# Two more slots for h, and new orders and fillers in a macaron mixture-of-experts kernel

### Which function is being tuned?

```
x = x + 0.5 * ffn(layernorm(x))          # first expert stage
x = x + attention(layernorm(x)) @ Wo + bo  # 16 query heads, one key/value head, causal
x = x + 0.5 * ffn(layernorm(x))          # second expert stage, same weights

ffn(x): p = softmax(x @ gate.T); the 8 best of 32 experts, normed weights
        experts 5..8 are moved onto one of the first 4 where their similarity is >= 0.5
        y = sum over experts e of cw[:, e] * ((silu(x @ Wg_e.T) * (x @ Wu_e.T)) @ Wd_e.T)
# x is (4, 256, 256), 32 experts with 96 hidden columns each, all float32
```

### What was edited?

The ring of h slots grows from six to eight. All four lists of steps are put in a new order: on VectorE the later w_lo are spread between other steps and two of them (WL 16, WL 17) go to GpSimd; on GpSimd the attention constants come first, and wqvk_lo (WQ) before the pads and weighting 4. Fillers go from 49 to 45 in all and stand at other places. Three more units (5, 9, 12) take the hidden activation from tanh with one more VectorE product in each half, in place of silu.

```diff
--- before.py
+++ after.py
@@ -27,7 +27,7 @@
 CHUNK = KC * HC
 PARTS = 3
 CHUNKS = G * PARTS
-HR = 6
+HR = 8
 GU_BANKS = 3
 HB = 4
 QW = 64
@@ -69,36 +69,36 @@
 
 
 PE_STEPS = steps("""
-    XT 0, FL 0, XT 1, GU 0 0, RL 0, GU 0 1, GU 1 0, GU 1 1, R2a 0, GU 2 0, R2b 0 1, R2b 0 0, GU 2 1, GU 3 0, GU 3 1, GU 4 0,
-    FL 1, FL 2, GU 4 1, FL 3, TR 0, GU 5 0, GU 5 1, TR 1, DN 0, GU 6 0, TR 2, DN 1, GU 6 1, DN 2, TR 3, GU 7 0, DN 3, TR 4,
-    GU 7 1, GU 8 0, TR 5, DN 4, DN 5, TR 6, GU 8 1, GU 9 0, TR 7, GU 9 1, DN 6, TR 8, DN 7, GU 10 0, TR 9, GU 10 1, XT 2,
-    GU 11 0, QV 0, KT 0, GU 11 1, QT 1, QT 0, DN 8, DN 9, SC 0 0, TR 10, SC 0 1, DN 10, TR 11, PT 0 0, DN 11, PT 0 1, SC 0 2,
-    SC 0 3, FL 4, PV 0 0, PV 0 1, XT 3, PT 0 2, KT 1, FL 6, PT 0 3, SC 1 0, SC 1 1, SC 1 2, QV 1, FL 7, PV 0 2, PT 1 0, PV 0 3,
-    SC 1 3, PT 1 1, FL 10, PT 1 2, PV 1 0, PV 1 1, PT 1 3, FL 12, PV 1 2, PV 1 3, FL 13, AT 0, AT 1, OW 0, OW 1, FL 16, XT 4,
-    RL 1, GU 12 0, GU 12 1, R2a 1, GU 13 0, R2b 1 0, GU 13 1, FL 17, GU 14 0, GU 14 1, GU 15 0, GU 15 1, GU 16 0, TR 12, GU 16 1,
+    XT 0, FL 0, XT 1, GU 0 0, RL 0, GU 0 1, GU 1 0, FL 1, GU 1 1, R2a 0, R2b 0 1, R2b 0 0, GU 2 0, GU 2 1, GU 3 0, GU 3 1,
+    GU 4 0, FL 2, GU 4 1, TR 0, FL 3, GU 5 0, GU 5 1, TR 1, DN 0, GU 6 0, TR 2, DN 1, GU 6 1, DN 2, TR 3, GU 7 0, DN 3, TR 4,
+    GU 7 1, GU 8 0, TR 5, DN 4, DN 5, TR 6, GU 8 1, GU 9 0, TR 7, DN 6, GU 9 1, TR 8, DN 7, GU 10 0, TR 9, GU 10 1, XT 2,
+    GU 11 0, QV 0, GU 11 1, KT 0, DN 8, QT 1, QT 0, DN 9, SC 0 0, TR 10, SC 0 1, DN 10, TR 11, PT 0 0, DN 11, PT 0 1, SC 0 2,
+    SC 0 3, PV 0 0, FL 4, PV 0 1, XT 3, PT 0 2, KT 1, PT 0 3, FL 6, SC 1 0, SC 1 1, QV 1, SC 1 2, FL 7, PV 0 2, PT 1 0, SC 1 3,
+    PV 0 3, PT 1 1, PT 1 2, FL 10, PV 1 0, PV 1 1, PT 1 3, FL 12, PV 1 2, PV 1 3, AT 0, FL 13, AT 1, OW 0, OW 1, FL 16, FL 17,
+    XT 4, RL 1, GU 12 0, GU 12 1, R2a 1, GU 13 0, R2b 1 0, GU 13 1, GU 14 0, GU 14 1, GU 15 0, GU 15 1, GU 16 0, TR 12, GU 16 1,
     GU 17 0, TR 13, DN 12, GU 17 1, TR 14, DN 13, TR 15, DN 14, TR 16, DN 15, TR 17, DN 16, DN 17""")
 ACT_STEPS = steps("""
-    XT 0, GW, W 0, W 1, XT 1, W 2, RL 0, GU 0 0, GU 0 1, W 3, W 4, GU 1 0, GU 1 1, R2a 0, W 5, W 6, GU 2 0, GU 2 1, GU 3 0,
-    GU 3 1, W 7, GU 4 0, W 8, W 9, TR 0, GU 4 1, W 10, GU 5 0, W 11, TR 1, W 12, W 13, GU 5 1, TR 2, W 14, W 15, GU 6 0, GU 6 1,
-    TR 3, TR 4, GU 7 0, GU 7 1, W 16, WQ, TR 5, W 17, GU 8 0, TR 6, GU 8 1, TR 7, GU 9 0, GU 9 1, TR 8, GU 10 0, GU 10 1, XT 2,
-    GU 11 0, QV 0, GU 11 1, KT 0, TR 9, QT 1, QT 0, TR 10, SC 0 0, TR 11, SC 0 1, PT 0 0, PT 0 1, SC 0 2, SC 0 3, XT 3, KT 1,
-    PT 0 2, PT 0 3, SC 1 0, CM 0, SC 1 1, PT 1 0, SC 1 2, PT 1 1, SC 1 3, CM 1, PT 1 2, PT 1 3, AT 0, AT 1, XT 4, RL 1, GU 12 0,
-    R2a 1, GU 12 1, GU 13 0, GU 13 1, GU 14 0, GU 14 1, GU 15 0, GU 15 1, TR 12, GU 16 0, GU 16 1, GU 17 0, TR 13, GU 17 1,
+    XT 0, W 0, GW, W 1, XT 1, W 2, RL 0, GU 0 0, GU 0 1, W 3, W 4, GU 1 0, R2a 0, W 5, GU 1 1, W 6, GU 2 0, GU 2 1, W 7, GU 3 0,
+    W 8, W 9, GU 3 1, GU 4 0, GU 4 1, W 10, TR 0, W 11, GU 5 0, TR 1, W 12, W 13, GU 5 1, WQ, TR 2, GU 6 0, W 14, W 15, TR 3,
+    GU 6 1, GU 7 0, W 16, TR 4, GU 7 1, TR 5, GU 8 0, W 17, TR 6, GU 8 1, GU 9 0, TR 7, GU 9 1, TR 8, TR 9, GU 10 0, XT 2, QV 0,
+    GU 10 1, GU 11 0, KT 0, GU 11 1, QT 1, QT 0, TR 10, SC 0 0, TR 11, SC 0 1, PT 0 0, PT 0 1, SC 0 2, SC 0 3, XT 3, KT 1,
+    PT 0 2, PT 0 3, SC 1 0, SC 1 1, PT 1 0, SC 1 2, CM 0, PT 1 1, SC 1 3, PT 1 2, PT 1 3, CM 1, AT 0, AT 1, XT 4, RL 1, GU 12 0,
+    R2a 1, GU 12 1, GU 13 0, GU 13 1, GU 14 0, GU 14 1, GU 15 0, GU 15 1, GU 16 0, TR 12, GU 16 1, GU 17 0, TR 13, GU 17 1,
     TR 14, TR 15, TR 16, TR 17""")
 DVE_STEPS = steps("""
-    LNa 0, LNe 0, LNb 0, LNa 1, LNe 1, XT 0, LNb 1, WL 0, XT 1, WL 1, RL 0, R1a 0, R1b 0, WL 2, R1c 0, R1d 0, GU 0 0, GU 0 1,
-    R1e 0, R1f 0, WL 3, WL 4, GU 1 0, R2b 0 0, R2x 0 0, GU 1 1, R2b 0 1, GU 2 0, GU 2 1, R2x 0 1, GU 3 0, R2c 0, R2d 0, R2e 0,
-    R2f 0, R2g 0, GU 3 1, WL 8, WL 9, GU 4 0, TR 0, GU 4 1, GU 5 0, WL 11, TR 1, WL 12, TR 2, WL 14, GU 5 1, WL 15, TR 3, GU 6 0,
-    GU 6 1, TR 4, GU 7 0, TR 5, GU 7 1, WL 16, GU 8 0, TR 6, GU 8 1, WL 17, GU 9 0, TR 7, GU 9 1, TR 8, XA 0, LNa 2, LNe 2,
-    LNb 2, GU 10 0, XT 2, GU 10 1, GU 11 0, QV 0, TR 9, KT 0, SC 0 0, GU 11 1, TR 10, SC 0 1, TR 11, XA 1, LNa 3, SC 0 2, SC 0 3,
-    LNe 3, LNb 3, PV 0, XT 3, KT 1, SC 1 0, SC 1 1, SC 1 2, QV 1, PV 1, PT 1 0, SC 1 3, PT 1 1, PT 1 2, PT 1 3, NO 0, NO 1, OW,
-    LNa 4, LNb 4, XT 4, RL 1, LNe 4, R1a 1, R1b 1, R1c 1, R1d 1, R1e 1, R1f 1, GU 12 0, GU 12 1, GU 13 0, R2b 1 0, R2x 1 0,
-    GU 13 1, R2c 1, R2d 1, GU 14 0, GU 14 1, R2e 1, R2f 1, R2g 1, GU 15 0, GU 15 1, TR 12, GU 16 0, TR 13, GU 16 1, TR 14,
-    GU 17 0, GU 17 1, TR 15, TR 16, TR 17, XA 2""")
+    LNa 0, LNe 0, LNb 0, LNa 1, LNe 1, XT 0, LNb 1, WL 0, XT 1, WL 1, RL 0, R1a 0, R1b 0, R1c 0, R1d 0, WL 2, GU 0 0, R1e 0,
+    GU 0 1, WL 3, R1f 0, WL 4, R2b 0 0, GU 1 0, GU 1 1, R2x 0 0, GU 2 0, R2b 0 1, GU 2 1, R2x 0 1, R2c 0, R2d 0, GU 3 0, R2e 0,
+    R2f 0, R2g 0, WL 8, GU 3 1, GU 4 0, WL 9, TR 0, GU 4 1, WL 11, TR 1, GU 5 0, WL 12, GU 5 1, TR 2, WL 14, WL 15, TR 3, GU 6 0,
+    GU 6 1, TR 4, TR 5, GU 7 0, GU 7 1, TR 6, GU 8 0, GU 8 1, TR 7, GU 9 0, GU 9 1, TR 8, XA 0, LNa 2, LNe 2, LNb 2, XT 2,
+    GU 10 0, GU 10 1, GU 11 0, QV 0, TR 9, KT 0, SC 0 0, GU 11 1, TR 10, SC 0 1, TR 11, XA 1, LNa 3, SC 0 2, SC 0 3, LNe 3,
+    LNb 3, PV 0, XT 3, KT 1, SC 1 0, SC 1 1, QV 1, SC 1 2, PT 1 0, PV 1, SC 1 3, PT 1 1, PT 1 2, PT 1 3, NO 0, NO 1, OW, LNa 4,
+    LNb 4, XT 4, LNe 4, RL 1, R1a 1, R1b 1, R1c 1, R1d 1, R1e 1, R1f 1, GU 12 0, GU 12 1, R2b 1 0, R2x 1 0, GU 13 0, R2c 1,
+    GU 13 1, R2d 1, GU 14 0, GU 14 1, R2e 1, R2f 1, R2g 1, GU 15 0, GU 15 1, TR 12, GU 16 0, TR 13, GU 16 1, TR 14, GU 17 0,
+    TR 15, GU 17 1, TR 16, TR 17, XA 2""")
 POOL_STEPS = steps("""
-    LNp 0, LNp 1, ATC, GW, CONST, WL 5, WL 6, CW 0, CW 1, CW 2, CW 3, WL 7, PADS, CW 4, CW 5, WL 10, WL 13, CW 6, CW 7, CW 8, WQ,
-    CW 9, XA 0, LNp 2, CW 10, QV 0, CW 11, PT 0 0, PT 0 1, LNp 3, PT 0 2, CS 0, PT 0 3, QV 1, CM 0, CS 1, CM 1, LNp 4, CW 12,
-    CW 13, CW 14, CW 15, CW 16, CW 17""")
+    ATC, LNp 0, LNp 1, GW, CONST, WL 5, WL 6, CW 0, CW 1, CW 2, CW 3, WL 7, WQ, PADS, CW 4, WL 10, CW 5, WL 13, CW 6, CW 7,
+    WL 16, CW 8, WL 17, CW 9, LNp 2, CW 10, QV 0, CW 11, PT 0 0, PT 0 1, LNp 3, PT 0 2, XA 0, CS 0, PT 0 3, QV 1, CS 1, CM 0,
+    CM 1, LNp 4, CW 12, CW 13, CW 14, CW 15, CW 16, CW 17""")
 JOBS = ("XT", "RL", "R2a", "R2b", "QV", "KT", "QT", "SC", "PT", "PV", "AT")
 JOB_BANKS = 3
 
@@ -121,10 +121,10 @@
 FILL = {step: n for n, step in enumerate(s for s in PE_STEPS if s[0] in JOBS)}
 JOB = {step: n for n, step in enumerate(s for s in FILL if not takes_spare(s) and not joins_last(s))}
 COPY = {step: n for n, step in enumerate(s for s in ACT_STEPS if split_in_bank(s))}
-TANH_UNITS = [6, 10]
-
-
-FILLS = {0: 11, 1: 2, 2: 10, 3: 0, 4: 5, 6: 3, 7: 4, 10: 2, 12: 4, 13: 2, 16: 6, 17: 0}
+TANH_UNITS = [5, 6, 9, 10, 12]
+
+
+FILLS = {0: 12, 1: 0, 2: 9, 3: 1, 4: 4, 6: 3, 7: 3, 10: 1, 12: 4, 13: 2, 16: 3, 17: 3}
 FILLS_OF_ATTENTION, FILLS_AFTER_ATTENTION = 4, 14
 
 LOADS = [(0, 0), (0, 1), (1, 0), (1, 1), (0, 2), (2, 0), (2, 1), (1, 2), (3, 0), (3, 1), (2, 2), (4, 0), (4, 1), (3, 2), (5, 0), (5, 1), (4, 2), (5, 2)]
```

### What did one profiled run look like?

The page is one execution under the profiler, slowest core; times in us unless marked ns, Lnnn a source line. Parts: engine busy times, 40 slices in busy tenths (PEclk is TensorE's granted clock), DMA queues, the critical chain, the costliest instruction groups (busy, mean ns, idle before and its releaser), DMA issues.

```text
span 135.2 us, 2439 instructions; the slowest of 8 cores (134.6 to 135.2 us)
## 1 busy us (share of the span) xinstructions
PE 122.5 (91%) x882; PEld 99.2 (73%) x882; DVE 81.8 (60%) x190; ACT 68.2 (50%) x142; POOL 53.8 (40%) x70
## 2 busy tenths in 40 slices
PE   0399888999899999999999899999986999999992
PEld 0238565856799989898898787778735788888991
DVE  0645899899998637636622555386643788333331
ACT  3137795385686186341351997699311832443310
POOL 4331008529994994494130325163101000913300
DMA  5799999999810000000000000000000000000001
GB/s 86 161 336 306 308 343 281 286 379 357 220 66 0 0 5 2 0 0 0 7 0 0 0 0 5 0 0 5 5 0 0 0 2 0 0 7 0 0 0 39
DMA packets 3948, 10.84 MB, mean 80 GB/s; under 512 B 864, under 2 KB 1376, under 8 KB 3936
## 3 DMA queue, kind: packets, MB, share of 16 engines
q1 hardware_dynamic: 3936, 10.69, 26.1%
HBM read 10.55 MB, written 0.13 MB: 79 GB/s over the span
## 4 chain that ended last, share of the span: by engine, by line
PE 76%; DVE 13%; ACT 4%; issue 3%; DMA 2%; POOL 0%; DVEq 0%
PE gu L730 30%; PE dn L730 25%; PE job L730 9%; PE tr L823 6%; DVE w_lo L650 5%; PE job L887 3%; DMA x<-x_in 2%; PE job L770 1%; DVE h L664 1%; ACT L497 1%; ACT L468 1%; DVE cw L646 1%; ACT probs L497 1%; DVE stats L546 1%; PE job L865 1%
## 5 line engine op out<-in xcount | busy, mean ns | idle before, releaser
L294 POOL TENSOR_TENSOR h<-h,cw 128x512 f32<-128x512 f32 x18 | 23.6, 1327 | 33.4 <-DVE h L664 16.6
L730 PE MATMUL gu<-w_hi,xt_hi 128*128 128x512 f32 x72 | 30.2, 420 | 2.4 <-DVE h L664 2.3
L730 PE MATMUL gu<-w_lo,xt_hi 128*128 128x512 f32 x72 | 28.3, 393 | 0.0
L670 DVE TENSOR_TENSOR ht_lo<-tr,ht_hi 128x512 fp32r<-128x512 f32 x18 | 12.4, 690 | 20.0 <-ACT ht_hi L422 20.0
L730 PE MATMUL gu<-w_hi,xt_lo 128*128 128x512 f32 x72 | 22.5, 393 | 0.0
L422 ACT ACTIVATE ht_hi<-tr 128x512 fp32r<-128x512 f32 x18 | 10.8, 599 | 21.1 <-PE tr L823 21.1
L650 DVE TENSOR_TENSOR w_lo<-raw,w_hi 128x1024 fp32r<-128x1024 f32 x13 | 18.7, 1448 | 2.4 <-ACT w_hi L422 2.4
L422 ACT ACTIVATE w_hi<-raw 128x1024 fp32r<-128x1024 f32 x18 | 18.5, 1058 | 0.9 <-DMA raw<-weights 0.9
L730 PE MATMUL dn<-w_hi,ht_hi 128*128 128x256 f32 x72 | 18.8, 296 | 0.0
L730 PEld LDWEIGHTS gu<-w_hi,xt_hi 128*128 128x128 f32 x72 | 13.7, 190 | 5.9 <-DVE w_lo L650 1.9
L730 PE MATMUL dn<-w_lo,ht_hi 128*128 128x256 f32 x72 | 17.7, 278 | 0.0
(11 more groups left out here) (149 smaller groups left out, 184.8 us busy)
## 6 DMA issues: line engine op xcount, KB each, us to landing
raw<-weights SPq DMA_DIRECT2D x18, 512.0 KB, 14.4
raw_qvk<-qvk_w SPq DMA_DIRECT2D x1, 400.0 KB, 15.1
x<-x_in SPq DMA_DIRECT2D x2, 128.0 KB, 2.7
wo_sb<-wo SPq DMA_DIRECT2D x1, 256.0 KB, 15.7
bo_sb<-bo SPq DMA_DIRECT2D x1, 128.0 KB, 15.7
out_x<-x SPq DMA_DIRECT2D x1, 128.0 KB, 1.7
sim_bd<-sim SPq DMA_DIRECT2D x4, 4.0 KB, 6.6
gate_raw<-gate_t SPq DMA_DIRECT2D x1, 32.0 KB, 6.0
```

The source lines that it names most:

```text
L294: V.tensor_tensor(mine, mine, cw[:, t, :, None].to_broadcast([P, E, EF]), ALU.mult).then_inc(weighed, 1)
L670: V.tensor_tensor(ht_lo[:, n % 2, :], tr_bank[:, 0:FC * P], ht_hi[:, n % 2, :].bitcast(f32), ALU.subtract).then_inc(ht_ready, 1)
L730: return nc.tensor.matmul(out_, lhs, rhs, start=start, stop=stop, **kw)
```

### How long did it take before?

| | |
|---|---|
| time, median of 3 runs | 136.86 us (136.75 to 137.12) |
| time of the profiled execution | 137.02 us |
| its span on the slowest core | 135.2 us (cores 134.6 to 135.2) |
| granted TensorE clock, all cores | 1.0 |
| TensorE busy | 122.5 us (91%) |
| VectorE busy | 81.8 us (60%) |
| ScalarE busy | 68.2 us (50%) |
| GpSimd busy | 53.8 us (40%) |
| filler matmuls (ident_b) into the dn bank | 43, 13.0 us |
| w_lo on VectorE | 13, 1448 ns mean |
| w_lo on GpSimd | 5, 2632 ns mean |
| weightings on GpSimd | 18, 1327 ns mean |

### Did it help?

Faster: a run takes 0.86% less time than it did.

The kernel before took 137.03 us in the same comparison, the median of five runs. Of the five runs of the changed kernel two took 135.79 and 135.97 us. The other three took 138.22 to 138.32 us, longer than before, with a mean granted clock of 0.975 on one to three single cores, and the ratio leaves these out: it is 0.9914, with a 95% interval of 0.9887 to 0.9941, or 1.18 us less (0.81 to 1.55). The median of all five is 138.22 us, 1.2 us more than before. So the gain described first holds while every core keeps its clock; what takes it back is the subject of the last four experiments.

What follows compares the result with a forecast made beforehand. TensorE was taken to set the pace from 36 us on, with VectorE leading only up to about 34 us. Terms -0.3 + 0.2 - 0.4 = -0.5 us gave 136.4 us, range 135.5 to 137.3.

Steps and rivals of the forecast that it cites:

- The w_lo step: VectorE behind the router: h products between the two late w_lo save part of their 1.6 us stretch; gain 0.3 us.
- the fillers of attention: In attention three fillers go, two counted as on the path at 0.22 us each; gain 0.4 us.
- The router's result within 0.3 us of where it was: Ahead of the router's result VectorE has the same work in another order; result expected within 0.3 us.
- The first filler group: One more filler in the first group at 0.43 us, part perhaps hidden by an earlier ScalarE split; loss 0.2 us.
- The fillers ahead of gate-up 4 1: Twelve fillers become nine, one behind; TensorE only comes earlier to a wait for VectorE, so no separate gain.
- The splits moved to GpSimd and the slots: Two late w_lo go to GpSimd where TensorE is full, and more h slots remove no wait; no gain.
- The way to the other side: GpSimd's weighting 4, behind other work, misses its transpose and TensorE stands still; 137.4 us, chance of slower 0.22.

Runs made afterwards that it cites:

- the last four experiments: Whole change with six slots, 138.16 us; with two fillers put back in attention, 138.83; with both, 138.75; whole change again, 138.37.

### Why was the prediction right, and where its steps were off?

The change was forecast to save about 0.5 us and end at 136.4 us (135.5 to 137.3). The comparison gave a ratio of 0.9914, 1.18 us less (0.81 to 1.55), about 135.9 us. Direction and range held for the two of five runs in which every core kept its clock. The other three took 138.2 to 138.3 us, outside the range, and the forecast had nothing for them. Between the same instructions the profiles show 0.81 us less. The step at the w_lo (0.3 us forecast, 0.67 measured) was undersized by more than half, for a reason that the forecast had the wrong way round, and the fillers of attention (0.4 us forecast, 0.14 measured) were oversized. That the sum came near is in part luck: one step was 0.37 us short and the other 0.26 us too much.

**Main cause.** Two w_lo (subtractions of 128x1024, both inputs in the core's own memory) stand on VectorE right behind the router's last reduction, where GpSimd also starts to weigh h. Before, one product of 0.4 us stood ahead of them, GpSimd began 0.09 us ahead of the first w_lo, and the two w_lo took 4.05 us. In the changed kernel the first w_lo comes first, starts 0.23 us ahead of GpSimd and takes 1.22 us, the second 1.42. From the router's last reduction to the first down product it takes 6.98 us instead of 7.65, on every core: 0.67 of the 0.81 us. With this order put back and all else of the change kept, the stretch took 7.62 us and the ratio was 0.9996 (0.9970 to 1.0023). With this order and one filler less alone, on the kernel before, the ratio was 0.9946 (0.9925 to 0.9967), and everything behind the router took 103.51 us against 103.49 with the whole change and 104.30 before.

The Trainium skill, page "SBUF — State Buffer", section "Who interferes with whom", says that a VectorE instruction with two inputs in SBUF contends with a GpSimd instruction that reads SBUF, that the ports the two share are an exclusive lock, and that issue order decides who blocks. The traces agree: the engine that started 0.1 to 0.23 us earlier was not stretched, and the later one lost most of the time that the other still had to run. A w_lo behind a weighting took 2.04 us instead of 1.22, 0.82 us more, of 0.96 left of the weighting; a weighting behind a w_lo took 1.91 us instead of 1.06, 0.85 us more, of 0.99 left of the w_lo.

**The w_lo step, 0.3 us.** It said that the first late w_lo would still start together with the weightings and be stretched, and that the products between the two would save half of the stretch of 1.6 us and take 0.7 us of it back; by these terms 0.1 us is left, and 0.3 was put down. The first half is what failed. "Together" was not a tie: a step of 0.4 us decides who is first. With the first w_lo alone moved ahead of one product, it took 1.21 us on all cores and the stretch was 6.85 us, 0.80 less. With only a product put between the two, the first still took 2.04 us and the stretch was 7.25, 0.40 less. Nor did the products take time back: before, gate-up 5 1 was already released by one of them, behind both w_lo, at 34.24 us; with the product ahead of the second w_lo it waits for that w_lo alone, or for nothing. The step measures 0.67 us, not 0.3.

**The router's result within 0.3 us of where it was.** Right: from the router's first reduction to its last it took 14.85 us before and 14.80 after. What lies ahead of it depends on when x and the weights land, and spreads by 0.7 to 1.7 us between cores of one kernel.

**The first filler group, a loss of 0.2 us.** Seen on some cores only. On the slowest core of each profile the twelve fillers took 4.90 us, as the eleven had, but only because the last of the twelve came faster than the others. The fillers have a spacing of 0.43 us at first, and on most cores 0.22 us from some point of the group on, which differs from core to core: the eleven took 3.71 to 4.90 us, the twelve 4.13 to 5.08. In a second profile of the changed kernel four cores kept 0.43 us to the end and took 5.33 us, 0.43 more than the longest before, which is the whole price of one filler. How much of it reaches the time of the kernel no run isolates.

**The fillers ahead of gate-up 4 1.** They count for nothing, as was said. With the new counts alone on the kernel before, that stretch stayed at 7.65 us.

**The fillers of attention, a gain of 0.4 us.** Oversized. One less ahead of the third norm's transpose gave 0.14 to 0.16 us. Behind it two less gave nothing in the old order (17.69 us against 17.70); in the new order the stretch took 17.72 us, and with both put back 18.05, so there they only make up for what the order costs. That a filler stands in the chain says that TensorE was in it at that moment, not that the next step would come sooner without it.

**The splits moved to GpSimd and the slots.** Right that they bring nothing: TensorE is full from 36 to 66 us in both kernels, and with six slots instead of eight the stretches are the same to 0.02 us.

**The way to the other side.** It was looked for in a late weighting on GpSimd, at 137.4 us; TensorE was busy for all of 36 to 66 us, so that weighting held nothing up. It lies in the clock. Measured again later, the same changed kernel took 138.37 us, ratio 1.0095 (1.0076 to 1.0113): there four of eight cores had a granted clock of 0.50 from about 90 to 97 us, in attention, and needed 19.8 us instead of 17.7 for it, 2.1 us more, which is more than the change saves. The forecast put this at nothing, without a term for it. With six slots for h the kernel took 138.16 us, with two more fillers in attention 138.83, with both 138.75, so neither eight slots nor the thinner fillers there are the cause, and which step of the new order is stays open. The cores that fell were those, six of six, on which the first group of fillers had kept its spacing of 0.43 us to the end; four others with the same start, in two other kernels with the new order in attention, did not fall. With the w_lo order alone put back, two of twelve runs had a core at a mean of 0.975, against three of five and six of six with the whole change; in 26 runs of the three kernels that moved only steps at the w_lo, one of them with a filler less, none had. The small rebuilt kernel (the w_lo order and one filler) has the gain, and all its six runs lay between 136.22 and 136.55 us.

### What carries over to other kernels?

Where VectorE and GpSimd become ready on the same event and both read their own memory, look at which of them starts first, to the tenth of a microsecond, and give the first place to the one on the critical path; one step of 0.4 us moved out of the way was worth 0.80 us in its stretch here. Compare kernels by distances between the same instructions on each core, which repeated within 0.1 us where the clock held, rather than by spans that carry the jitter of the loads. And when fillers or the order around them change, read the granted clock of every core and of more than one run: a fall on a single core sets the time of the whole chip, and here it took back a gain that two of five runs showed.

### What did the runs show of the hardware that was not expected?

- A w_lo of 128x1024 took 1.20 to 1.22 us when it began 0.2 us ahead of a GpSimd weighting, and 2.03 to 2.05 us when it began 0.1 us behind one, on all cores of the profiles. The weighting lost in turn: a first weighting behind a w_lo took 1.91 us, one ahead of it 1.06.
- The granted clock fell to 0.50 in a stretch where the profile still shows TensorE busy for 2.00 of 2.00 us, on one to four of eight cores that run the same program with the same distances up to there, and cost 2.0 to 2.1 us each time. What TensorE did before it fell, from 88 us on, was three fillers, small matmuls of 128x17 and transposes, on the cores that fell as on those that did not. The Trainium skill, page "TensorE: Matmul & The Clock Gate", section "What's actually happening", names the two levels of 1.2 and 2.4 GHz; the rows of 1.00 and 0.50 agree.
- In the kernel before with only the filler counts of the change the granted clock fell at 103 us on three of eight cores, to a mean of 0.59 to 0.66 over 4 us. Behind the output projection, just ahead of it, three fillers stood in place of six; which of the changed counts is the cause was not tested.
- The cores of one execution do not start alike: in one profile the same twelve fillers took 4.62 us on one core, the last of them at a spacing of 0.22 us, and 5.33 us on another, all at 0.43 us; and the cores whose clock fell in attention 80 us later were all among those with 5.33.
